# First four expert tiles read from the first three groups' rows, gate steps interleaved with the next group, 71 granules

## The diff under test

The table for the first four tiles is computed beside slot 4 from the rows of the first three groups (`first_step`); their loads wait for these groups' scatters alone. The table of the other tiles, the pad rows and the waits for the last scatters move into the first slots of the expert loop. In the second pass the gate steps of the group before stand between the larger operations of the group at hand, the division is one operation in PSUM, and the numerators wait for the whole addition (`x2_done`) where they waited for each tile's division. The scaling of the last three weight pieces moves from slot 7 to slot 5, two low halves to slot 6, and the warming matmuls are gone. Singles are 7 instead of 8.

```diff
-    PAIRS, SINGLES = 2 * T // TS, E
+    PAIRS, SINGLES = 2 * T // TS, E - 1
+    FIRST = 4
+    LAST_SCALE = NG - 3
...
 # staged(): the written-out slots of the loop
     for k in range(4):
         slot(k // turn, k % turn, k)
+        if k in then:
+            then[k]()
...
 # SyncE
-            sp.wait_ge(tab_steps, 1)
-            (pad rows of 8 experts) ...
-            sp.wait_ge(tables, 1)
-            sp.wait_ge(spare_out, 16)
-            sp.wait_ge(pads_out, 16 * E)
+            sp.wait_ge(first_tables, 1)
             for k in range(BACK):
-                sp.wait_ge(scattered[k], SCATTERS * len(range(k, NG - 1, BACK)))
-            sp.wait_ge(last_six, 16 * 6)
-            sp.wait_ge(last_two, 16 * 2)
+                sp.wait_ge(scattered[k], SCATTERS)
+            sp.wait_ge(num_psum, GT * NG)
...
+            def padding():
+                (pad rows, tables, all scatters waited for) ...
-            staged(sp, NT, [(load_rows, 0)], turn=RING, alike=PAIRS)
+            staged(sp, NT, [(load_rows, 0)], turn=RING, alike=PAIRS, then={FIRST - 1: padding})
...
 # ScalarE: pieces 13, 14 rounded in slot 6, 15 in slot 7; tile 0 split and copied beside the last gate steps
+            written_out(NG, [(roundings2, 1), (z2t_copy, 1), (first_split, 1), (last_gap, 2), (normalise2, 1), (squares2, 1)])
...
 # VectorE, slot2: c = gate step of the group before, beside(k) = a table or scale step
-                for j in range(GT):
-                    divide(j)
+                    v.tensor_tensor(nd[:, :, :, 0:D], nd[:, :, :, 0:D],
+                                    rden[:].unsqueeze(3).broadcast_to([P, GT, NH, D]), ALU.mult).then_inc(att, 1)
...
                 c(v.tensor_reduce, mx[:, 0], lg, AX.X, ALU.max)
-                root(r, 4, ZSCALE, u)
+                beside(0)
+                if attend:
+                    dve.wait_ge(att, g + 1)
+                    v.tensor_tensor(x2[:, u]..., nd[:, :, :, 0:D], xr[:, u]..., ALU.add).then_inc(x2_done, 1)
                 c(v.tensor_tensor, eq[:], lg, wide(mx[:, 0]), ALU.is_equal)
+                beside(1)
+                if attend:
+                    statistics(x2[:, u], 0, stats2)
...
+                if k == NG - 2:
+                    low_half(NW - 3)
+                    low_half(NW - 2)
+
+            def last_row_numbers():
+                dve.wait_ge(wscale, NB)
+                slot2(NG // 2, 0, attend=False)
+                tail_table(0)
+                low_half(NW - 1)
...
-            staged(dve, NT, [(split_lo, 0), (hidden, 1), (result, 2)], turn=RING, alike=PAIRS)
+            def tables_head():
+                for k in range(1, 21):
+                    tail_table(k)
+            def tables_tail():
+                for k in range(21, 28):
+                    tail_table(k)
+                dve.wait_ge(tab_steps, tail_count[0])
+                v.memset(htmp[:], 0.0).then_inc(tables, 1)
+            staged(dve, NT, [(split_lo, 0), (hidden, 1), (result, 2)], turn=RING, alike=PAIRS,
+                   then={0: last_row_numbers, 1: tables_head, 2: tables_tail, FIRST - 1: singles})
...
 # TensorE
-            def numerators(i, u):
+            def numerators(i, u, tiles):
...
-                for j in range(GT):
+                if not early(g, 1):
+                    pe.wait_ge(x2_done, g)
+                for j in tiles:
-                    if not early(g, 1):
-                        pe.wait_ge(att, GT * (g - 1) + j + 1)
...
-            written_out(NG, [(last_sum, 1), (numerators, 0), (turn2, 1), (rank, 2), (logits, 1)])
-            pe.wait_ge(tables, 1)
-            pe.wait_ge(last_six, 16 * 6)
-            keep_warm(warm, 7, 12)
+            written_out(NG, [(last_sum, 1), (turn2, 1), (lambda i, u: numerators(i, u, range(3)), 0), (rank_in_time, 2),
+                             (lambda i, u: numerators(i, u, (3,)), 0), (logits, 1)])
+            pe.wait_ge(x2_done, NG)
+            pe.wait_ge(first_tables, 1)
             staged(pe, NT, [(layer1, 1), (turn_rows, 0), (layer2, 2)], turn=RING, alike=PAIRS,
-                   second=[(turn_rows, 0), (layer1, 1)])
+                   second=[(turn_rows, 0), (layer1, 1)], then={0: lambda: rank((NG - 1) // 2, (NG - 1) % 2), FIRST - 1: singles})
```

More of the change, by code:

```diff
@@ L47, in early, with staged @@
     return isinstance(number, int) and number < count
-def staged(eng, n, steps, turn=2, alike=None, second=None):
+def staged(eng, n, steps, turn=2, alike=None, second=None, then={}):
     alike = alike or n
@@ L101, in attention_moe @@
     BACK = 3
+    FIRST = 4
+    assert 2 * GT * P * BACK - E * (TS - 1) > (FIRST - 1) * TS and FIRST == RING
+    LAST_SCALE = NG - 3
     SCATTERS = 16 * 2 * GT
@@ L177, in attention_moe @@
         tile_exp = sb("tile_exp", [1, NT], I32)
+        st = sb("bn_st", [P, GT, 6])
+        mv = sb("mean_var", [P, GT, 2])
+        rstd = sb("rstd", [P, 2, GT])
+        ve = sb("ve", [P, GT])
+        half = sb("half", [P, GT], I32)
+        nt = sb("newton", [P, 2, GT])
+        singles_past = sb("singles_past", [1, SINGLES, E])
+        sums = sb("sums", [1, 2, PAIRS])
+        step_row = sb("step_row", [1, 2, E])
         s12 = ExitStack()
@@ L424, in load_rows @@
                 if early(i, 1) and u == 2:
[L426 to L427 removed]
+                    sp.wait_ge(logit_psum, NG)
+                    sp.wait_ge(wlo, NW - 1)
                     sp.dma_start(b2_sb[:].rearrange("p e c -> p (e c)"), b2.partition_broadcast(P)).then_inc(b2_in, 16)
@@ L435, in load_rows @@
                              scratch[dyn(r, H * P)].rearrange("(p h) r -> p (h r)", p=P)).then_inc(rows_in[u], 16)
-            staged(sp, NT, [(load_rows, 0)], turn=RING, alike=PAIRS)
+            def padding():
+                sp.wait_ge(tab_steps, 1)
+                for e in range(E):
+                    r = sp.value_load(pad_row[0:1, e:e + 1], min_val=0, max_val=E * CAP - TS)
+                    sp.dma_start(scratch[dyn(r, TS)].rearrange("(p s) r -> p s r", p=P),
+                                 pad[:].unsqueeze(1).broadcast_to([P, TS // P, ROW])).then_inc(pads_out, 16)
+                sp.wait_ge(tables, 1)
+                sp.wait_ge(spare_out, 16)
+                sp.wait_ge(pads_out, 16 * E)
+                for k in range(BACK):
+                    sp.wait_ge(scattered[k], SCATTERS * len(range(k, NG, BACK)))
+            staged(sp, NT, [(load_rows, 0)], turn=RING, alike=PAIRS, then={FIRST - 1: padding})
         @block.gpsimd
@@ L625, in gap, with split_hi, squares2, roundings2 @@
                 a.activation(wts[:, 1], wts[:, 0], ACT.Exp, scale=1.0 / ZSCALE).then_inc(gap_exp, 1)
[L627 to L633, removed]
-                j = RING * i + u
[L635 to L640, removed]
+            def split_hi(i, u):
+                j = RING * i + u
+                H = halves(j)
+                act.wait_ge(rows_in[u], 16 * (i + 1))
+                if not early(j, 2):
+                    act.wait_ge(zin_psum, j - 1)
+                a.activation(zsplit[:, u % 2, 0:H, 0:C], rin[:, u, 0:H, 0:C].bitcast(F32), ACT.Copy).then_inc(zhi, 1)
+            def squares2(i, u):
+                if 2 * i + u < len(BATCHES[NG + 1]):
+                    w_square(BATCHES[NG + 1][2 * i + u])
+            def roundings2(i, u):
+                g = 2 * i + u
+                if g == NG - 2:
+                    round_piece(NW - 3)
+                    round_piece(NW - 2)
+                elif g == NG - 1:
+                    round_piece(NW - 1)
+            def first_split(i, u):
+                if last_group(i, u):
+                    split_hi(0, 0)
+            def last_gap(i, u):
+                if last_group(i, u):
+                    zin_copy(0, 0)
+                gap(i, u)
             def zin_copy(i, u):
@@ L650, in zin_copy, with hi_part @@
                              ACT.Copy).then_inc(zin_sb, 1)
-            def split_hi(i, u):
+            written_out(NG, [(roundings2, 1), (z2t_copy, 1), (first_split, 1), (last_gap, 2), (normalise2, 1), (squares2, 1)])
+            def hi_part(i, u):
                 j = RING * i + u
[L654 to L658, removed]
+                W = halves(j) * P
+                for k in range(4):
+                    act.wait_ge(hx_done, 4 * j + k + 1)
+                    if k == 0 and early(j, 2):
+                        for m in range(2):
+                            act.wait_ge(x2_out[m], 8 * NG)
+                    elif k == 0:
+                        act.wait_ge(l2_psum, j - 1)
+                    a.activation(hhi[u % 2][:, 2 * k:2 * k + 2, 0:W], hx[:, k, :, 0:W], ACT.Relu).then_inc(hi_done, 1)
             def meta_copy(i, u):
@@ L680, in weigh, with not_first, singles @@
                                  scale=meta[:, u, h].bitcast(F32)[:, dyn(e)]).then_inc(y_done, 1)
[L682 to L687, removed]
+            def not_first(f):
+                return lambda i, u: None if early(RING * i + u, 1) else f(i, u)
+            def singles():
```

(170 more changed lines are left out.)

223 lines of the change are left out of this document (85 added, 138 removed).

## The computation

```python
Q, K = elu(LN(x) @ Wq + bq) + 1, elu(LN(x) @ Wk + bk) + 1        # per head, D = 32
KV   = einsum('nshd,nshv->nhdv', K, (LN(x) @ Wv + bv) / L)
Z    = 1 / (einsum('nlhd,nhd->nlh', Q, K.sum(1)) + EPS)
x    = x + einsum('nlhd,nhdv,nlh->nlhv', Q, KV, Z) * L
xf   = LN(x)                                                     # [T, 256]
scores, idx = top_k(softmax(xf @ gate_w.T), 2); scores /= sum(scores)
h    = relu(einsum('td,ehd->teh', xf, w1) + b1)
out  = x + sum over the two chosen e of score_e * (h[:, e] @ w2[e].T + b2[e])
```

## The kernel as it stood

| what | value |
|---|---|
| time, median of 3 (range) | 653.85 us (653.66 to 654.64) |
| profiled execution: its own time, its span | 652.66 us, 650.9 us |
| busy: PE, DVE, ACT, POOL | 576.5, 481.2, 319.9, 184.9 us |
| chain that ended last: PE's share of the span | 59% |
| matmuls of layer 1 (L1341); of layer 2 (L1359, L1361) | 201.7 us; 173.6 and 115.2 us |
| granted PE clock at 200 to 210, 210 to 220, 230 to 237.2, 237.2 to 248 us | 0.50, 0.50, 0.87, 1.00 |
| scatters (L488): count, mean, the last one issued at | 64, 1029 ns, 223.46 us |
| first load of a tile's rows (L434) issued at | 226.72 us |
| PE busy from 210 to 220 and from 220 to 230 us | 0.00 and 0.95 us |

### One profiled run, no edit

One profiled execution on the slowest core, in us unless ns is written; L12 is line 12 of the kernel. 1 busy time (PEld: TensorE's weight loads), 2 busy tenths in 40 slices (PEclk: granted clock), 3 DMA queues, 4 the chain that ended last, 5 costly groups with the idle time before them and its releaser, 6 DMA issues.

```text
span 650.9 us, 15228 instructions
## 1 busy us (share of the span) xinstructions
PE 576.5 (89%) x4261; PEld 446.1 (69%) x4262; DVE 481.2 (74%) x1292; ACT 319.9 (49%) x569; POOL 184.9 (28%) x163
## 2 busy tenths in 40 slices
PE   6999999678673079999999999999999999999992
PEld 5777776678663057777777777777777778776771
DVE  6899986888998557777777777776767777776671
ACT  3998987243234134444444444444444444444440
POOL 4000000047777601131313131313131323233122
PEclk9999999776665589999999999999999999999998
DMA  8878516556743442333233332323332322223100
GB/s 308 350 262 316 217 47 200 176 187 238 247 178 135 164 150 45 48 53 49 51 47 54 45 53 41 57 42 56 45 55 41 57 41 40 29 36 52 23 3 1
DMA packets 30151, 68.98 MB, mean 106 GB/s; under 512 B 5408, under 2 KB 16544, under 8 KB 27936
## 3 DMA queue, kind: packets, MB, share of 16 engines
q1 hardware_dynamic: 16672, 51.18, 23.3%
q0 software_dynamic: 13440, 17.32, 15.4%
HBM read 41.40 MB, written 28.13 MB: 107 GB/s over the span
## 4 chain that ended last, share of the span: by engine, by line
PE 59%; issue 3%; DVE 2%; DMA 2%; POOL 2%; ACT 1%; DVEq 0%; POOLq 0%; ACTq 0%
PE ps L1341 28%; PE ps L1359 18%; PE ps L1361 9%; PE ps L1375 2%; POOL rows_by_expert L488 2%; DMA out<-y,meta 2%; PE ps L1149 1%; DVE yv L1077 1%; DVE yu L1074 1%; ACT zin L648 0%; ACT y L679 0%; DMA rows_by_expert<-rows,idx 0%; POOL out L507 0%; DVE zsplit L1114 0%; DVE wts L703 0%
## 5 line engine op out<-in xcount | busy, mean ns | idle before, releaser
L1341 PE MATMUL ps<-zin,w_split 128*128 128x256 f16 (+1 forms) x1920 | 201.7, 262 | 1.0 <-ACT zin L648 0.4
L507 POOL DMA_INDIRECT out<-y,meta x72 | 112.3, 1560 | 308.1 <-ACT y L679 289.2
L1341 PEld LDWEIGHTS ps<-zin,w_split 128*128 x1920 | 174.9, 98 | 23.7 <-issue 2.5
L1359 PE MATMUL ps<-w_split,hhi 128*128 x576 | 173.6, 379 | 1.8 <-DVE yv L1077 1.3
L640 ACT ACTIVATE hhi<-hx 128x512 f16<-128x512 f32 (+1 forms) x160 | 93.3, 587 | 120.6 <-DVE hx L1089 120.0
L1089 DVE SCALAR_TENSOR_TENSOR hx<-ps,l_scale,b_scaled 128x512 f32<-128x512 f32 (+1 forms) x160 | 107.5, 692 | 15.8 <-issue 9.0
L1361 PE MATMUL ps<-w_split,hlo 128*128 x576 | 115.2, 273 | 0.0
L488 POOL DMA_INDIRECT rows_by_expert<-rows,idx x64 | 65.8, 1029 | 148.5 <-ACT rows L613 127.6
L1096 DVE SCALAR_TENSOR_TENSOR hlo<-hx,hhi 128x512 f16<-128x512 f32 (+1 forms) x160 | 101.3, 633 | 7.0 <-ACT hhi L640 0.9
L1361 PEld LDWEIGHTS ps<-w_split,hlo 128*128 128x128 f16 x576 | 56.3, 98 | 61.1
L679 ACT ACTIVATE y<-yv,meta 128x256 f32<-128x256 f32 x72 | 36.5, 508 | 96.5 <-DVE yv L1077 93.0
(11 more groups left out here) (184 smaller groups left out, 629.7 us busy)
## 6 DMA issues: line engine op xcount, KB each, us to landing
w_split<-w SPq DMA_DIRECT2D x14, 1024.0 KB, 8.7
rin<-rows_by_expert SPq DMA_DIRECT2D x32, 272.0 KB, 2.7
x_ring<-x SPq DMA_DIRECT2D x16, 512.0 KB, 4.2
q_transposed<-qt_ring SPq DMA_DIRECT2D x8, 512.0 KB, 3.0
qt_ring<-q_transposed SPq DMA_DIRECT2D x8, 512.0 KB, 5.5
out<-x SPq DMA_DIRECT2D x8, 512.0 KB, 6.5
w_stage<-w SPq DMA_DIRECT2D x2, 1024.0 KB, 7.4
out<-y,meta POOLq DMA_INDIRECT x72, 3.8
```

The source lines that it names most:

```text
L507: g.indirect_dma_start(out=out, out_offset=bass.IndirectOffsetOnAxis(ap=meta[:, u, h, E:E + 1], axis=0), in_=y[:, u % 2, h], in_offset=Non ...
L1341: ins = t.matmul(ps[:, k, h * TS:h * TS + W], w, zin[:, u % 2, zz, 0:W], start=(n == 0), stop=(n == 3 * CC - 1))
L1359: t.matmul(ps[:, 4 + h], hhi[:, u % 2, c, h * P:(h + 1) * P], both, start=(c == 0), stop=False)
```

## Expected

Gate steps, table, last scatters, low halves and first loads were taken to bound layer 1's start, then TensorE. 653.85 - 22 (start) - 5.45 (single) + 6 (given back) = 632.4 us, 8 times in 10 between 626 and 641.

## Measured

Change in run time: -4.2%.

The changed kernel takes 626.0 us (median of 4 runs, 625.54 to 626.92) against 653.75 us, a ratio of 0.958 with a 95% interval of 0.956 to 0.959: 27.7 us faster. The profiled execution took 625.54 us, with a span of 623.5 us against 650.9.

What follows compares the result with a forecast made beforehand.

Steps and rivals of the forecast that it cites:

- the earlier start: Expert loop: layer 1 of the first tile starts at about 215 us instead of 237.16, 22 us earlier.
- what is given back: First tiles of the expert loop: 6 us lost again, to unwarmed first matmuls and table steps on VectorE.
- the single: End of the expert loop: one single less is half a pair, saving 5.45 us.
- What bounds the stage: Before layer 1: gate steps, table, last scatters, low halves and first loads set its start; then TensorE, 10.89 us a pair.
- interleaving the gate steps: Gate stage slots on VectorE: saves a few tenths of each 10.94 us slot, about 3 us in all.
- TensorE's numerators: Gate stage slots: starting only after the whole addition, they keep a slot from getting much shorter than 10.94 us.
- From the last gate steps to layer 1: Before the expert loop: 4.8 us of gate steps, one low half (2.34), split and turn of tile 1 (about 1.3).
- The steps that compute the scales of the expert layers: Scale steps that stood before the last gate steps are hidden, 1.8 us less.
- The cold clock: First matmuls of the expert loop run at clock 0.50 without warming, costing some 2 us.
- The table steps: Between the first tiles: about 40 steps on VectorE, 0.2 us each, of which some 4 us reach TensorE.

## Looking back

### Why the prediction came out as it did

Forecast were 632.4 us with a range of 626 to 641; measured were 626.0 us, on the range's lower edge. The mechanism was right: the expert loop starts earlier because its first tiles no longer wait for the last scatters, table and low halves, and the end follows that start. The change is faster because layer 1 of the first tile starts at 204.98 us instead of 237.16. From the start of the last group's gate steps to layer 1 it takes 9.1 us where it took 31.6, which is 22 of these 32 us and was forecast; the other 10 come from those gate steps beginning at 195.84 instead of 205.58 us. Of the 32 us, 11 are given back in the first tiles, and the missing single adds 6.5 us. All three terms of the sum were mis-sized: the earlier start (22 us forecast, 32.2 measured), what is given back (6 and 11) and the single (5.45 and 6.5 to 7.0). That the time still fell inside the range is partly luck: the start and the single would have put it at 621 us, and 5 us of losses that were not foreseen brought it back.

- **What bounds the stage.** Forecast was that in the old kernel the gate steps, then table, scatters and low halves set the start of layer 1 of the expert loop, and that TensorE sets the time from there. So it was. With the first loads held back until six groups were scattered instead of three, layer 1 started 12.9 us later and the span grew by 13.0 us, while the loop itself took no longer; the kernel took 10.9 us more.
- **What was in neither the change's description nor the forecast.** The first loads do not wait for three groups' scatters alone. Those were all issued by 163.79 us; the load came at 189.88, right behind the store of the last addition (187.20). ScalarE then split the first tile ahead of the exponential of the seventh group's gate steps, and VectorE stood idle for 1.86 us. With the loads held back this wait was 12.60 us, and it carried the delay to layer 1. No run removed the wait.
- **The step that failed: that interleaving the gate steps would save a few tenths of each slot, about 3 us in all.** A slot is the stretch in which VectorE handles one of the eight groups of tokens; the small gate steps of the group before now stand between its larger operations. A slot fell from 10.94 us to 9.03 (9.0 to 9.9 over five of them). The eighth slot began 7.6 us earlier (191.62 to 183.98 us) with 4.5 us of low halves newly in front of it, so the change in the slots saved 12 us, four times the forecast. With the gate steps put back behind the attention part, and all else left, slots took 10.8 to 11.5 us, the eighth began 10.8 us later and the kernel took 11.5 us more. So this is the largest cause beside the shorter gap before layer 1: of a gain of 27.7 us, 11.5 go when it is undone. In a chain the small VectorE steps started 0.20 to 0.23 us after one another, while with an independent step between two of a chain the starts are 0.09 to 0.12 us apart. The old kernel had this pairing for nine of the steps only; the changed one has it for nearly all. The Trainium skill ("VectorE: DVE Perf Modes", sections "The DRAIN you can't avoid" and "Two Vector instructions with no wait between them") says that a held instruction starts only when every earlier Vector instruction has finished, and that one that is not held starts earlier; the trace agrees with the latter, with starts 0.10 us apart for steps that each take 0.16 to 0.19 us.
- **Why that step was wrong.** It was argued that TensorE's numerators, which now wait for the whole addition, would keep a slot from getting shorter. They didn't: TensorE still stood idle 1.6 to 2.5 us in each slot, waiting for the addition, and the next slot's first VectorE step followed the row numbers by 0.14 us. VectorE was the bound, busy 45.8 of the 47 us from 133 to 180 us. TensorE also kept more of its clock: 0.80 and 0.83 of full speed were granted from 160 to 170 and 170 to 180 us, against 0.65 over the same 20 us in the old kernel.
- **From the last gate steps to layer 1.** Forecast were about 9 us (4.8 of gate steps, one low half, split and turn); it took 9.1 (195.84 to 204.98 us). The steps that compute the scales of the expert layers stood between gate steps and cost no time of their own, as forecast.
- **Given back: forecast 6 us, measured 11.** The cold clock cost 1.6 us (96 matmuls in 12.26 us, against 10.65), where some 2 were forecast. The clock granted from 200 to 204.9 us was 0.50 of full speed, the lower of its two levels, after TensorE had been busy for 1 of these 4.9 us. The Trainium skill ("TensorE: Matmul & The Clock Gate", Part 1) says that the clock of an idle array is half the full one; the trace agrees. The table steps, which VectorE now takes between the first tiles, were forecast at 4 us and cost about 5, in two stalls of TensorE: 1.8 us each before the turns at 219.00 and 232.26 us, and 0.3 to 0.5 us behind each, where the old kernel had none. What was missed is the reading of the seven singles' expert numbers between the third and the fourth tile's layer 1: TensorE stood for 2.83 us, and the next layer 1 took 7.08 us and not 5.40, since the granted clock had fallen again (0.75 from 241.6 to 248.5 us). With each number read only where it is first used, the kernel took 4.2 us less, a ratio of 0.951 against 0.958 to the old kernel. The old kernel made such reads ahead of the loop, while TensorE had nothing else to do (it was busy for 0.95 us from 210 to 230).
- **One single less: forecast 5.45 us, measured 6.7.** With the eighth single put back the kernel took 6.7 us more (5.1 to 8.4 by an estimate from the intervals of the two ratios); the traces say 6.5 to 7.0. Half a pair was the wrong price: layer 1 of a single takes as many matmuls as that of a pair, 3.0 to 4.4 us against 5.40, and from the second on singles stand 6.3 to 7.2 us apart.

Together: a start 10 us earlier than forecast, 5 us more given back, 1 us more saved by the single; 632.4 - 10 + 5 - 1 = 626.4 us.

What stays open: no run put the old table and its waits back ahead of the loop, so the 22 us are read from the traces and from the run with the loads held back. How the 12 us of the slots divide between the gate steps' place and the operations that were merged was measured only from one side. With the order put back and the merged division and new waits kept, 1.4 of the 12 us stayed, all from the first two slots. The division itself takes 1.23 us for 1.42; in the new order small steps fill the wait behind it, so a part of the 10.8 us may be its own. The stalls from the table steps and the 1.86 us behind the first load were read from the trace, not taken away in a run.

### What to carry to other kernels

Price a chain of tiny VectorE operations by the distance between its starts, alone and interleaved, and not by its busy time: here 0.2 against 0.1 us, and with the old order put back the kernel took 11.5 us more. When a stage is moved under another, look for what was hidden in the old wait (here seven register reads): it comes to the surface in the new place, and a gap on TensorE can be paid twice, here as 2.83 us of idle time and 1.7 us of lower clock. When one tile's work is put among another stage's, look at what stands behind it in the same engine's order: here an exponential of the gate waited for the first tile's rows. Price the small tile by its own rows, since half the width is not half the time.

### What the runs showed of the hardware

- Reading expert numbers from memory into an engine's registers: the stop of TensorE was 2.83 us with seven and 3.42 us with eight of them, about 0.4 us each. Every pair inside the loop has its own read, and from 260 to 555 us no idle time of TensorE stands beside them; spread over the singles the reads put these 0.3 us further apart.
- After the stop of 2.83 us before 241.56 the granted clock was 0.75 over the next 6.9 us, and 48 matmuls took 7.08 us where they take 5.40. After the two stops of 1.8 us before 219.00 and 232.26 it was 1.00. That isn't safe to carry over: in the run with the gate steps put back, the same two stops (1.6 and 1.8 us) were followed by a granted clock of 0.78 from 246 to 253 us.
- 48 matmuls over 128 columns, with a new 128 by 128 f16 weight each, took 3.0 to 4.4 us, and 48 over 256 columns took 5.40: half the columns is not half the time.
- VectorE: small operations (128x4 to 128x32, f32) that each take 0.16 to 0.19 us started 0.09 to 0.12 us apart when neighbours were independent, and 0.20 to 0.23 us apart when each waited for the one before.
